# Zero products on TensorE in waits, two norms made one, and a new order of calls, in a hybrid attention stack

**Profiler page.** The page is one execution under the profiler, slowest core; times in us unless marked ns, Lnnn a source line. Parts: engine busy times, 40 slices in busy tenths (PEclk is TensorE's granted clock), DMA queues, the critical chain, the costliest instruction groups (busy, mean ns, idle before and its releaser), DMA issues.

```text
span 640.1 us, 14283 instructions; the slowest of 8 cores (638.6 to 640.1 us)
## 1 busy us (share of the span) xinstructions
PE 530.2 (83%) x5020; PEld 361.2 (56%) x5020; DVE 480.6 (75%) x1275; ACT 437.0 (68%) x852; POOL 369.2 (58%) x471
## 2 busy tenths in 40 slices
PE   4677998898889888986968879888988898889865
PEld 3433675576556655754735536655755566557554
DVE  2366789889888888886252978888888888888952
ACT  1025777877787778774746557778777877787762
POOL 6245577558656865582030755865586568556830
PEclk9988999999999999997969889999999999999977
DMA  8600112022021120110201021120220211100000
GB/s 238 212 1 1 68 68 100 2 91 77 2 101 68 67 86 16 68 67 2 100 2 67 2 100 68 68 97 6 72 98 2 101 67 67 35 2 2 2 6 4
DMA packets 6118, 36.76 MB, mean 57 GB/s; under 512 B 672, under 2 KB 928, under 8 KB 2592
## 3 DMA queue, kind: packets, MB, share of 16 engines
q1 hardware_dynamic: 6048, 35.86, 16.3%
HBM read 35.73 MB, written 0.13 MB: 56 GB/s over the span
## 4 chain that ended last, share of the span: by engine, by line
PE 54%; DVE 24%; issue 10%; ACT 7%; POOL 3%; DMA 2%; DVEq 0%; POOLq 0%; ACTq 0%; SPq 0%
PE sc L467 8%; PE pj L415 7%; DVE turned L982 6%; PE mm L520 5%; PE tp L441 5%; DVE ssq L938 4%; PE pj L428 4%; PE mm L546 3%; PE mm L534 3%; PE pv L497 3%; PE pv L534 3%; DVE prT L1027 3%; PE sc L497 2%; DVE sums L1005 2%; PE mm L369 2%
## 5 line engine op out<-in xcount | busy, mean ns | idle before, releaser
L1211 POOL TENSOR_TENSOR pr<-pr,rs 128x512 f32<-128x512 f32 x52 | 54.1, 1043 | 205.4 <-DVE rs L1019 205.4
L415 PE MATMUL pj<-attn_w,x_in 128*128 128x512 f32 x192 | 107.2, 664 | 51.7 <-DVE turned L982 30.8
L1237 POOL TENSOR_TENSOR rot<-turned 128x512 f32<-128x512 f32 x96 | 121.2, 1273 | 22.0 <-DVE turned L982 18.9
L982 DVE TENSOR_TENSOR turned<-pj,tabs 128x1024 f32<-128x1024 f32 x96 | 116.4, 1213 | 4.2 <-ACT sq L678 3.9
L1246 POOL TENSOR_TENSOR rot<-rot,rn 128x512 f32<-128x512 f32 x96 | 99.1, 1043 | 9.5 <-DVE rn L838 7.7
L678 ACT ACTIVATE sq<-pj 128x512 f32<-128x512 f32 x96 | 57.3, 598 | 46.5 <-PE pj L415 43.4
L1224 POOL COPY dense<-prT 32x256 f32<-32x256 f32 x208 | 82.2, 395 | 10.0 <-DVE prT L1027 0.4
L415 PEld LDWEIGHTS pj<-attn_w,x_in 128*128 128x128 f32 x192 | 32.2, 198 | 95.3 <-DVE turned L982 56.5
L721 ACT ACTIVATE dense<-prT 32x256 f32<-32x256 f32 x156 | 64.8, 416 | 6.8 <-DVE prT L1027 4.7
L441 PE MATMUL tp<-early_sb,rot 128*128 128x128 f32 x416 | 62.7, 280 | 7.3 <-POOL rot L1246 5.9
L701 ACT ACTIVATE kT<-tp 64x512 f32<-64x512 f32 x104 | 61.4, 590 | 8.1 <-PE tp L441 6.9
(11 more groups left out here) (157 smaller groups left out, 970.3 us busy)
## 6 DMA issues: line engine op xcount, KB each, us to landing
attn_w<-attn_w SPq DMA_DIRECT2D x26, 1024.0 KB, 5.8
ffn_w<-ffn_w SPq DMA_DIRECT2D x12, 533.0 KB, 3.7
late_sb<-late SPq DMA_DIRECT2D x1, 1547.5 KB, 10.1
early_sb<-early SPq DMA_DIRECT2D x1, 321.0 KB, 3.5
out<-out_sb SPq DMA_DIRECT2D x2, 64.0 KB, 1.5
```

What stands on the lines that cost most here:

```text
L415: pe.matmul(pj[j % 2][:, :], x, w_qk(layer)[:, j * 512:(j + 1) * 512], start=True, stop=True).then_inc(pj_filled, 1)
L982: dve.tensor_tensor(turned[:, j, :, :].rearrange("p k (h c) -> p k h c", c=DH), by_head(pj[j % 2][:, :]).unsqueeze(1).to_broadcast([128, 2 ...
L1237: pool.tensor_tensor(dst, by_cos, by_sin[:, :, ::-1, :], ALU.add).then_inc(added, 1)
```

**Timings so far.**

- time, median of 3 runs: 642.97 us (642.13 to 643.0)
- the profiled execution: its time, its span: 641.99 us, 640.1 us
- spans of the 8 cores: 638.6 to 640.1 us
- TensorE busy (matmul): 530.2 us, 83%
- VectorE busy: 480.6 us, 75%
- ScalarE busy: 437.0 us, 68%
- GpSimd busy: 369.2 us, 58%
- the chain that ended last: TensorE 54%, VectorE 24%, issue 10%, ScalarE 7%

**Reference program.**

```python
x = x + linear_attention(layernorm(x))            # 64-wide, phi = elu + 1, causal
x = x + stack(layernorm(x))                       # six layers, below
x = x + gated_local_attention(layernorm(x))       # 16 heads of 64, window 32, sigmoid gates
x = x + stack(layernorm(x))                       # the same six layers and weights

def stack(x):
    for i in range(6):
        x = attn_layer(shift_tokens(x), ...) + x  # q, k l2-normed, rotary, windows of 32
        x = ffn_layer(shift_tokens(x), ...) + x   # layer norm, W1, a * gelu(gate), W2
    return x

def layernorm(x):                                 # the outer norms
    return (x - mean(x)) / sqrt(var(x) + 1e-5)

def gated_local_attention(x):
    xn = x / max(norm(x), 1e-12) * sqrt(128) * gamma    # an RMS norm of its own
    ...
```

**Change tried.** Three things. TensorE gets `keep_busy(n)`, which issues n bf16 products of a tile of zeros, 128x128 by 128x512, into a bank that holds nothing then; it is called ahead of the first wait and in the waits of the norms, of the linear attention and of `between_stacks`. The layer norm "n1" and the RMS norm behind it become one norm, without epsilon and with another least variance. And the calls in the loop stand in another order on every engine: most of it is the same cycle begun at another call, for which the unit's number is shifted; the calls that really change places are listed below the diff.

```diff
-        NORMS += [("n1", _n), ("rms", _n)]
+        NORMS.append(("rms", _n))
...
-CENTRED_AT = {name: k for k, name in enumerate(x for x in NORMS if x[0] != "rms")}
+LEAST_VAR = 1e-24 / D * 1e-5
...
+        idle_in = sb("idle_in", [128, 512], BF16)
...
-        h_tile = sb("h_tile", [128, 128])
...
 # TensorE
+            def keep_busy(times):
+                for _ in range(times):
+                    pe.matmul(tp[1][:, :], idle_in[:, 0:128], idle_in[:, :], start=True, stop=True)
...
                 last.then_inc(a_pj, 1)
+                keep_busy(8)
                 pe.wait_ge(a_phi, 2)
...
                           skip_group_check=True).then_inc(a_sc, 1)
+                keep_busy(3)
                 pe.wait_ge(a_masked, 2)
...
                 pe.matmul(mm[:, 0:T], a_wo, a_o[:, :], start=True, stop=True).then_inc(a_ydone, 1)
+                keep_busy(5)
...
 # norm_both
                 last.then_inc(both_vars, 1)
+                keep_busy(5)
                 pe.wait_ge(both_steps, BOTH_STEPS * (k + 1))
...
                 last.then_inc(both_spread, 1)
+                keep_busy(2)
+            pe.wait_ge(idle_set, 1)
+            keep_busy(9)
             pe.wait_ge(early_in, 16)
             norm_both(0)
...
 # between_stacks, LAST_OF_F1
                     if i == 0:
+                        keep_busy(4)
                         pe.wait_ge(x_stack, 2 * (t + 1))
-                        norm_centre(("n1", m), tile(xT, t))
+                        norm_centre(("rms", m), tile(xT, t))
                     elif i < 3:
-                        (norm_var, norm_spread)[i - 1](("n1", m))
-                    elif i < 5:
-                        (norm_var, norm_spread)[i - 3](("rms", m))
+                        (norm_var, norm_spread)[i - 1](("rms", m))
+                        keep_busy((5, 2)[i - 1])
...
 # between_stacks, B_UNITS
                         (norm_var, norm_spread)[i - 1](("n2", m))
+                        keep_busy((5, 2)[i - 1])
...
 # ScalarE: square_h is gone
-                        square_centred(("n1", m))
-                    elif i == 1:
-                        square_h(("rms", m), m)
+                        square_centred(("rms", m))
...
 # VectorE: norm_scale is gone
-                        dve.tensor_scalar(pv_var, pv_var, 1e-24 / D, None, ALU.max).then_inc(clamped, 1)
+                        dve.tensor_scalar(pv_var, pv_var, LEAST_VAR, None, ALU.max).then_inc(clamped, 1)
...
-                dve.scalar_tensor_tensor(out=tile(xb_in, m % TILES), in0=h_tile[:, :], scalar=gamma, in1=pv_spread,
+                dve.wait_ge(cen_set, NORM_AT[("rms", m)] + 1)
+                dve.scalar_tensor_tensor(out=tile(xb_in, m % TILES), in0=cen[:, :], scalar=gamma, in1=pv_spread,
...
+            dve.memset(idle_in[:, :], 0.0).then_inc(idle_set, 1)
```

More of the change, by code:

```diff
@@ L261, in build @@
         out_done = sem("out_done")
+        idle_set = sem("idle_set")
         zeroed, halved, tabled = sem("zeroed"), sem("halved"), sem("tabled")
@@ L283, in build @@
         stack_done, x_stack, x_b, x_out = sem("stack_done"), sem("x_stack"), sem("x_b"), sem("x_out")
-        h_set = sem("h_set")
         both_filled, both_squared, both_kept = sem("both_filled"), sem("both_squared"), sem("both_kept")
@@ L612, in between_stacks @@
                         (norm_var, norm_spread)[i - 1](("n2", m))
+                        keep_busy((5, 2)[i - 1])
             for step in STEPS:
+                between_stacks(step - 3, 2)
+                project_qk(step - 1, 0)
+                project_qk(step - 1, 1)
+                project_qk(step - 1, 2)
+                values(step - 2, 0)
+                project_qk(step - 1, 3)
+                between_stacks(step - 3, 3)
+                values(step - 2, 1)
+                out_proj(step - 2, 0)
+                out_proj(step - 2, 1)
+                transpose_qk(step - 1, 0)
+                transpose_qk(step - 1, 1)
+                mid_centre(step - 2)
+                project_v(step - 1, 0)
+                mid_var(step - 2)
+                scores_mask(step - 1, 0)
+                scores_mask(step - 1, 1)
+                transpose_qk(step - 1, 2)
                 project_v(step - 1, 1)
@@ L620, in _ @@
                 ffn_hidden(step - 2, 0)
-                scores_mask(step - 1, 1)
                 scores(step - 1, 1)
@@ L625, in _ @@
                 between_stacks(step - 2, 1)
[L626 to L644, removed]
         @block.scalar
@@ L648, in square_centred @@
             def square_centred(name):
-                act.wait_ge(cen_filled, CENTRED_AT[name] + 1)
+                act.wait_ge(cen_filled, NORM_AT[name] + 1)
                 act.activation(csq[:, :], mm_y, ACT.Square).then_inc(csq_done, 1)
@@ L737, in set_mid @@
                 if f:
-                    act.wait_ge(cen_filled, CENTRED_AT[("ffn", FFN_UNITS[f - 1])] + 1)
+                    act.wait_ge(cen_filled, NORM_AT[("ffn", FFN_UNITS[f - 1])] + 1)
                 for dst, y in zip(halves(x_mid, m % TILES), both(mm_y)):
@@ L759, in gelu @@
                                bias=b1[0:k, l, NCH + c:NCH + c + 1]).then_inc(gelu_done, 1)
-            def square_h(name, n):
-                act.wait_ge(h_set, n % TILES + 1)
-                act.activation(csq[:, :], h_tile[:, :], ACT.Square).then_inc(csq_done, 1)
             def gate_exp(n):
@@ L791, in _ @@
             for step in STEPS:
+                take_qk(step - 1, 3)
+                set_mid(step - 2)
+                between_stacks(step - 3, 1)
+                mid_squares(step - 2)
+                drain_qk(step - 1, 0)
+                drain_qk(step - 1, 1)
+                drain_qk(step - 1, 2)
+                take_v(step - 1, 0)
+                gelu(step - 2, 0)
+                drain_qk(step - 1, 3)
+                gelu(step - 2, 1)
+                gelu(step - 2, 2)
+                exps(step - 1, 0)
+                set_next(step - 2)
                 between_stacks(step - 2, 0)
                 exps(step - 1, 1)
-                between_stacks(step - 2, 1)
+                take_v(step - 1, 1)
+                take_qk(step, 0)
                 take_squares(step, 0)
+                place_before(step - 1, 0)
+                take_qk(step, 1)
                 take_squares(step, 1)
[L797 to L800, removed]
                 place_before(step - 1, 1)
@@ L803, in _ @@
                 outputs(step - 1, 0)
-                take_qk(step, 3)
                 take_squares(step, 3)
+                take_qk(step, 2)
                 outputs(step - 1, 1)
[L807 to L820, removed]
         @block.vector
@@ L894, in norm_root @@
                     norm_root_step(name, i)
[L896 to L899, removed]
             def norm_scale_shifted(name, t):
                 dve.wait_ge(spread_done, NORM_AT[name] + 1)
-                dve.wait_ge(cen_set, CENTRED_AT[name] + 1)
+                dve.wait_ge(cen_set, NORM_AT[name] + 1)
                 for dst, c, s in zip(halves(x_in, t), both(cen), both(pv_spread)):
@@ L1114, in between_stacks @@
                     if i == 1:
-                        norm_keep(("n1", m))
+                        norm_keep(("rms", m))
                     elif i == 2:
[L1117 to L1120, removed]
                         norm_root(("rms", m))
-                    elif i > 4:
-                        (b_input, b_gates, b_gates_plus)[i - 5](m)
+                    elif i > 2:
+                        (b_input, b_gates, b_gates_plus)[i - 3](m)
                 if m in B_UNITS:
@@ L1132, in _ @@
             for step in STEPS:
[L1133 to L1146, removed]
                 invert_sums(step - 1, 0)
                 weight_sums(step - 1, 1)
-                between_stacks(step - 2, 4)
                 invert_sums(step - 1, 1)
@@ L1152, in _ @@
                 turn(step, 0)
-                between_stacks(step - 2, 5)
                 transpose_weights(step - 1, 1)
@@ L1161, in _ @@
                 qk_root(step, 0, 3)
-                between_stacks(step - 2, 6)
+                sum_squares(step, 2)
                 qk_root(step, 0, 4)
@@ L1165, in _ @@
                 qk_root(step, 0, 6)
-                sum_squares(step, 2)
                 qk_root(step, 0, 7)
@@ L1169, in _ @@
                 sum_squares(step, 3)
+                turn(step, 2)
                 qk_root(step, 1, 0)
-                turn(step, 2)
                 qk_root(step, 1, 1)
@@ L1174, in _ @@
                 qk_root(step, 1, 3)
+                between_stacks(step - 2, 4)
                 qk_root(step, 1, 4)
@@ L1180, in _ @@
                 turn(step, 3)
+                between_stacks(step - 2, 5)
                 mid_root(step - 1, 0)
@@ L1186, in _ @@
                 mid_root(step - 1, 5)
+                mid_keep(step - 1)
                 add_attention(step - 1)
-                mid_keep(step - 1)
                 ffn_scale(step - 1)
+                ffn_offset(step - 1)
```

(24 more changed lines are left out.)

**After the run.** Change in run time: -2.9%.

The time went from 642.60 to 624.16 us (median of 4 runs, 621.97 to 624.64). The ratio is 0.9707, with a 95% interval of 0.9681 to 0.9732: faster by 2.9%. The profiled execution took 624.64 us; the spans of its cores go from 618.1 to 622.8 us, where before they lay between 638.6 and 640.1 us.

The account below looks back on a forecast made before the run. TensorE was taken to set the pace where the change acts, partly through its lower clock. 642.97 less 7.5 (opening), 7 (norm), 4 and 1.5 (clock) gave 623 us; the prediction was 623.5 us, between 616 and 632.5.

Parts of the forecast that it names:

- 7.5 us for the opening: Opening: fillers raise TensorE's clock by 11 us, so half of its 14.9 us in the chain goes, about 7.5 us.
- 7 for the norm: Between the stacks: the second norm disappears and the clamp moves into the one left, 3.5 us per tile, 7 us.
- 4 and 1.5 for the clock: Between the stacks: holding the clock up gives about 2 us per tile, 4 us, and some 1.5 us behind the gated layer.
- nothing inside the stacks: In the 24 other units: the new order shortens no wait clearly, 0, give or take 4 us.
- The fillers' terms: Gains from a higher TensorE clock: 7.5 us in the opening, 4 us between the stacks, 1.5 us behind the gated layer.
- the clock, once up, would stay up: Opening: if fillers bring the clock up by 11 us, half of TensorE's 14.9 us to 35.47 us goes, about 7.5 us.
- the very case that the forecast had named as its risk: Behind the first projections: eight low-clock fillers last 3.4 us in a 2.4 us wait; with order costs, about 655 us; slower 0.03.
- The removed stretch: Between the stacks: 297.30 to 300.98 us, 3.7 us, less 0.2 us for the clamp, 3.5 us for each of two tiles.

**Why the prediction was right in its sum and wrong in its terms.**

The forecast was 623.5 us, the measured time 624.16 us. The sum came out because misses cancelled, and that was luck. By stretch the forecast had 7.5 us for the opening, 12.5 us between the stacks (7 for the norm, 4 and 1.5 for the clock) and nothing inside the stacks. From slowest core to slowest core it was 2.4 us, 8.9 us and 6.0 us.

**The main cause.** Of the 18.4 us gained, the zero products on TensorE give the largest part: with them left out of the changed kernel it took 631.64 us, 1.26% or 8.1 us more, and with them added to the kernel that has one norm and the old order of calls the time fell from 639.68 to 629.79 us. The new order gives 6.0 to 7.4 us, the norm by itself 3.3 us. The greatest single piece of the zero products is the opening, where the first projection began at 32.9 us before and at 27.7 us after (median of the cores). A fp32 product of 256 columns took 1.22 us before and 0.70 us after, on the chain of waits that sets the end. The Trainium skill says why ("TensorE: Matmul & The Clock Gate", section "What's actually happening"): "the default state is throttled, and activity releases the throttle". The traces agree: before, the linear attention ran at the low clock (1.2 GHz) from end to end on the slowest core; with nine fillers ahead of the first input, the first product of 256 columns took 0.59 us instead of 1.22 us there.

**The fillers' terms: right in kind, too large.** The forecast let the fillers halve TensorE's part of the opening, 7.5 us, and added 4 us between the stacks and 1.5 us behind the gated layer. The opening gave 5 to 6 us on the fast cores and 2.4 us on the slowest, whose first projection still took 2.06 us. The step that failed is that the clock, once up, would stay up: on three of the 8 cores TensorE idled for 2.08 to 2.95 us until the late load landed, the next product began at the low clock, and on the two that had waited longest eight fillers took 3.3 to 3.5 us in a wait of 2.4 us, the very case that the forecast had named as its risk. The slowest core's clock came back and fell once more ahead of the first projection, for a reason that no run here isolates. The five cores whose wait was 1.68 us or less kept the high clock there; but with two calls of the loop put back it fell on two cores behind waits of 1.38 and 1.63 us, so the length of the wait does not decide alone. With seven more fillers in that wait the profiled execution had no slow core (spans 618.1 to 619.6 us), but on none of its cores did the load land as late as on those three, and the time only fell to 622.86 us, within the noise. The same page of the Trainium skill, in "Loop structure matters more than you think", names a long DMA wait between matmuls as the pattern in which TensorE goes cold; the slow cores of the changed kernel agree, with up to 1.12 us for a product that took 0.65 us where the load came earlier. Between the stacks the fillers gave 2.1 us with the new order and 2.8 us with the old one, where 5.5 us were forecast, in part because the faster projection then waits for other engines; and each stack became 1.2 us shorter by them, for which the forecast had no term.

**One norm instead of two: 7 us forecast, 3.3 us by itself.** The removed stretch was read correctly off the chain (3.7 us less a clamp of 0.2, two tiles). But a stretch taken off a chain does not shorten the chain by its length when something else was finishing beside it. With the norm alone changed, the way from the centring to the next unit's values went from 12.44 to 9.73 us, 2.7 us per tile. What finished beside the second norm were the softmax weights of the unit ahead. Before, VectorE had its transposed weights ready 0.6 us ahead of the gated projection; with one norm they came 1.9 us behind the projection's start, ScalarE placed them first, and the third product of the projection waited 0.79 us for ScalarE's copy. And on five cores the clock was low for longer: there the stretch between the stacks shrank from 59.6 us to 56.1 to 57.7 us only, against 53.7 to 53.8 us on the other three.

**The new order: 0 us forecast, 6.0 to 7.4 us measured.** This is the step that was most wrong. The forecast named a mask product, a value copy and a square that move, saw no wait that they shorten and called it zero, give or take 4 us; for the order between the stacks it had no term. With the old order put back the kernel took 629.79 us against 624.16. Two effects make it up. In the 24 units of the stacks two calls matter: the mask product no longer stands between ScalarE's last copy and the scores, and the placing of the weights no longer stands behind the second square, so the values do not wait for it. Putting these two back cost 3.2 us in each stack (628.20 us in all, by the ratios 5.3 us more); the mask alone cost 1.1 us in each, and the placing was not put back alone. The other moves together give nothing inside the stacks: with these two back the stacks were 1.0 to 1.6 us longer than in the old order. The timeline suggests why, and no run isolates it: the value copy, moved behind the exponential, delays the second square (2.36 us behind the start of the exponential instead of 2.12). Second, between the stacks ScalarE copies the gated projection ahead of placing the weights, where the old order makes TensorE wait 2.33 us for that copy: 53.3 us with the old order, 50.7 us with the new, and 51.4 us with only the two calls put back, which leaves the copy ahead. That it is the copy is read off the timeline; no run moves it alone.

**The parts are not additive between the stacks.** From the centring to the values: 12.44 us before, 9.73 us with the norm alone, 9.29 us with the fillers added, 9.00 to 9.29 us with the order added instead, and 7.94 us with both. So the fillers give 0.44 us with the old order and 1.06 us or more with the new one: alone they speed up a projection that then waits for ScalarE's copy, and the order alone frees a projection that still runs partly at the low clock (six passes 4.23 us, with the fillers 2.91 us). What stands at the end is GpSimd's placing, 1.08 us of waiting. A forecast that adds terms, each against the kernel before, misses this.

**What to carry to other kernels.**

Before taking a stretch off a chain at full price, look at what other engines did in its shadow: in a wait that disappears, the work that hid there comes up as the next wait, and the order of the calls on that engine decides how long it is. Count how long a gap the fillers leave uncovered at its worst, and where a load ends the gap take its latest landing over the cores, since the slowest core decides. Filling the gap is no sure cure: here seven more fillers gave 1.3 us, within the noise, and at the low clock each filler lasts twice as long (0.43 against 0.21 us). In a software pipeline of 24 like units, price moves of a quarter of a microsecond by asking for each moved call what stood directly behind it, as 0.3 us per unit is 1% of this kernel.

**What the runs showed of the hardware.**

The granted clock of the profile was not to be trusted at the start of these executions: before the change it stood at 1.00 from 0 to 32 us on the slowest core, while fp32 products of 256 columns took 1.22 us there, twice what they took in the same place after. The duration of a known product is the better sign: the bf16 product of 512 columns takes 0.43 us at the low clock and 0.21 us at the high one. The clock does not only fall in the wait for the late load. On two of the 8 cores of the changed kernel it fell in the middle of the second norm, on one at 23.6 us and on the other during the fillers that began at 26.9 us, where fillers stood in each wait and the gaps were 0.76 us and less: on the slowest core the five fillers there took 1.50 us and the spread behind them 1.22 us, on six others 1.24 and 0.71 us. The profiles of the four other kernels with fillers show the same fall on 5 of their 32 cores (a spread of 1.06 to 1.22 us). No run isolates it.

The same load landed, over the cores of the changed kernel's profiled execution, between 10.4 and 11.8 us after the start, and the three cores where it landed last were the three with the longest spans (620.1 to 622.8 us; the other five 618.1 to 618.7 us).
